# Memory attention, the state of the next chunk: the kept part scaled on ScalarE and added on VectorE

**Trace summary.** The page is one execution under the profiler, slowest core; times in us unless marked ns, Lnnn a source line. Parts: engine busy times, 40 slices in busy tenths (PEclk is TensorE's granted clock), DMA queues, the critical chain, the costliest instruction groups (busy, mean ns, idle before and its releaser), DMA issues. The chain is left out here.

```text
span 759.1 us, 15272 instructions
## 1 busy us (share of the span) xinstructions
PE 656.5 (86%) x5531; PEld 576.5 (76%) x5531; DVE 570.5 (75%) x1395; ACT 430.2 (57%) x1094; POOL 247.0 (33%) x206
## 2 busy tenths in 40 slices
PE   5449969999696899999999999999986489699996
PEld 2138969898585788989888898989864378689985
DVE  0878848883378989899898989987857689487851
ACT  1516545753255867687776768775632555457550
POOL 0033453032311526161543625161421244511302
PEclk9759999999799999999999999999997599889998
DMA  9949726070422214325141523405033545333400
GB/s 343 446 151 363 259 71 248 9 241 26 132 82 88 84 29 137 117 84 168 56 168 33 163 85 113 140 2 180 17 112 134 171 146 198 132 118 143 136 11 35
DMA packets 63586, 101.97 MB, mean 134 GB/s; under 512 B 8200, under 2 KB 50336, under 8 KB 63392
## 3 DMA queue, kind: packets, MB, share of 16 engines
q1 hardware_dynamic: 51536, 83.01, 31.9%
q0 software_dynamic: 3840, 10.49, 4.2%
q10 hardware_dynamic: 8144, 7.61, 3.3%
HBM read 87.31 MB, written 22.16 MB: 144 GB/s over the span
## 5 line engine op out<-in xcount | busy, mean ns | idle before, releaser
L544 DVE SCALAR_TENSOR_TENSOR moe_hidden_low<-ps,moe_hidden_high 128x256 fp32r<-128x256 f32 x128 | 54.0, 422 | 39.6 <-issue 18.4
L726 PE MATMUL ps<-moe_normedT_high,weights_high_up 128*128 128x320 f32 x252 | 82.5, 327 | 1.5 <-DVE moe_hidden_low L544 1.3
L727 PE MATMUL ps<-moe_normedT_low,weights_high_up 128*128 128x320 f32 x252 | 79.3, 315 | 0.0
L728 PE MATMUL ps<-moe_normedT_high,weights_low_up 128*128 128x320 f32 x252 | 79.2, 314 | 0.0
L726 PE MATMUL ps<-weights_high_down,moe_hidden_high 128*128 128x256 f32 x256 | 73.4, 287 | 0.0
L728 PE MATMUL ps<-weights_high_down,moe_hidden_low 128*128 128x256 f32 x256 | 71.6, 280 | 0.0
L727 PE MATMUL ps<-weights_low_down,moe_hidden_high 128*128 128x256 f32 x256 | 71.4, 279 | 0.0
L640 ACT CAST weights_high_down<-weights_raw_down 128x256 fp32r<-128x256 f32 x96 | 35.0, 407 | 39.5 <-PE ps L728 32.9
L680 ACT ACTIVATE moe_shared<-ps 128x64 f32<-128x64 f32 x128 | 28.8, 225 | 48.9 <-PE ps L728 28.4
L1247 POOL TENSOR_TENSOR weights_raw_up<-weights_raw_up,att_AB 128x1024 f32<-128x1024 f32 x8 | 17.6, 2196 | 114.0 <-DVE att_ENDS L1457 114.0
L726 PEld LDWEIGHTS ps<-moe_normedT_high,weights_high_up 128*128 128x128 f32 x252 | 49.3, 196 | 3.5 <-issue 1.9
(11 more groups left out here) (326 smaller groups left out, 2005.4 us busy)
## 6 DMA issues: line engine op xcount, KB each, us to landing
weights_raw_up<-in_w SPq DMA_DIRECT2D x16, 1024.0 KB
weights_raw_down<-in_w SPq DMA_DIRECT2D x16, 1024.0 KB
first_xt<-in_xT SPq DMA_DIRECT2D x8, 1024.0 KB, 7.4
weights_rows<-x SPq DMA_DIRECT2D x8, 1024.0 KB, 5.5
out_x<-weights_rows SPq DMA_DIRECT2D x8, 1024.0 KB, 4.5
weights_rows<-x ACTq DMA_DIRECT2D x7, 1024.0 KB, 5.5
att_AB<-decays_row SPq DMA_DIRECT2D x32, 129.0 KB, 2.9
att_eta<-rates_row SPq DMA_DIRECT2D x8, 512.0 KB, 3.9
```

The lines of the kernel that those rows point to most:

```text
L544: v.scalar_tensor_tensor(hidden_low[i][:, f, :], ps[:, 2 + (KF * i + f) % 3, WHOLE[i]], 0.0, hidden_high[i][:, f, :].bitcast(F32), ALU.max ...
L726: mm(dst, high_l, high_r, start=start, stop=False)
L727: mm(dst, high_l, low_r, start=False, stop=False)
L728: return mm(dst, low_l, high_r, start=False, stop=stop)
```

**Old kernel.**

| | us |
|---|---|
| median of three runs | 760.24 (759.68 to 760.70) |
| the profiled execution: its own time / its span | 760.91 / 759.1 |
| TensorE matmul busy over the span | 656.5 (86%) |
| VectorE / ScalarE / GpSimd busy | 570.5 / 430.2 / 247.0 |
| one step of the attention, 394.30 to 439.00 | 44.70 |
| in it, TensorE busy / VectorE / ScalarE / GpSimd | 43.84 / 40.45 / 33.48 / 18.63 |
| granted TensorE clock in that step | 1.00 of full speed |

**Reference program.**

```python
for c0 in range(0, S, CHUNK):          # CHUNK = 128, S = 1024
    g = grad_fn(W_state, k[:, sl], v[:, sl]) * GRAD_SCALE   # of |silu(k W1') W2' - v|^2
    g = g * minimum(MAX_GRAD_NORM / norm(g), 1.0)
    def step(Sm, Wm):                  # for each token of the chunk
        Sm = eta * Sm - theta * g
        Wm = (1.0 - alpha) * Wm + Sm
    # Wtraj: Wm after each token
    h = silu(einsum('btd,btod->bto', q[:, sl], W1t))
    outs.append(einsum('bto,btpo->btp', h, W2t))
out = concatenate(outs) @ Wo.T
out = out * rsqrt(mean(out * out) + EPS) * norm_g
return out * (hidden @ gW.T + gb)
```

**Change tried.** The old state's part in the new one is split. Its diagonal part (what is kept) is made by eight ScalarE instructions from `state` into `kept_state`, in two groups of four; VectorE adds it to the PSUM result and writes the new `state`. The cross term (S into W) stays on TensorE with `MIX` cut to 64 columns, and each product reads 64 rows and writes 64. ScalarE puts W2 of two sequences side by side in `w2_own`, so that four transposes replace eight; the two copies of the new state out of PSUM on ScalarE go. On TensorE `second_hidden` stands ahead of `mean_rates`, and the router's logits stand around `retrieve` and `gram` in place of around `queries`; ScalarE's and VectorE's parts of the logits move likewise. The decay rows get one more column.

```diff
             def new_state(c, par):            # TensorE
...
                 for b in range(B):
                     dst = wide(C)[:, b, :]
-                    mm(dst, MIX[:, b, :], state[par][:, b, D:3 * D], start=True, stop=False, skip_group_check=True)
                     mm(dst[:, 0:D], KM[:, b, :, :].rearrange("p a n -> p (a n)"), grad_w1[:, b, :],
+                       start=(b % HALF == 0), stop=False, skip_group_check=True)
+                    mm(dst[:, D:P], hid_m[:, b, :, :].rearrange("p a n -> p (a n)"), grad_w2[:, b, :],
                        start=False, stop=False, skip_group_check=True)
...
+                for i in range(HALF):
+                    for n, own, other in SIDES:
+                        b = n.start + i
+                        last = mm(wide(C)[own, b, :], MIX[other, b, :], state[par][other, b, D:3 * D], start=False,
+                                  stop=True, skip_group_check=True)
                 last.then_inc(state_made, 1)
-            def turn_state(st):
-                for b in range(B):
-                    cols = slice(D, 3 * D) if b < HALF else slice(0, 2 * D)
-                    last = nc.tensor.transpose(wide(C)[:, b, :], st[:, b, cols], t["ident"][:])
+            def turn_state(c):
+                pe.wait_ge(w2_own_ready, c + 1)
+                for i in range(HALF):
+                    last = nc.tensor.transpose(wide(C)[:, i, :], w2_own[:, i, :], t["ident"][:])
...
             def step(c, par, first):          # TensorE
...
                     turn_result(c - 1, 1)
+                second_hidden(c, par, first)
                 mean_rates(c + 1)
-                second_hidden(c, par, first)
                 gates(c + 1, 0)
                 new_state(c, par)
                 second_scores(c, par)
                 gates(c + 1, 1)
-                pe.wait_ge(state_copied, 2 * c + 2)
-                turn_state(state[1 - par])
+                turn_state(c + 1)
+                if not first:
+                    logit_products(c - 1)
                 retrieve(c, par)
                 gram(c + 1)
+                if not first:
+                    logit_turn(c - 1)
                 gates(c + 1, 2)
                 outputs(c, 0)
                 gates(c + 1, 3)
                 keys(c + 1, 1 - par)
-                if not first:
-                    logit_products(c - 1)
                 queries(c + 1, 1 - par)
-                if not first:
-                    logit_turn(c - 1)
                 hidden(c + 1, 1 - par, False)
...
+            def new_state(c, par):            # VectorE, between key_taps 2 and second_scores
+                dve.wait_ge(state_made, c + 1)
+                dve.wait_ge(state_scaled, B * c + B)
+                v.tensor_tensor(state[1 - par][:, :, D:3 * D], wide(C), kept_state[:], ALU.add).then_inc(state_added, 1)
...
+            def scaled_state(c, par, batches):    # ScalarE, 0-3 ahead of gradients, 4-7 behind kv_projection
...
+                for b in batches:
+                    s.activation(kept_state[:, b, :], state[par][:, b, D:3 * D], ACT.Copy,
+                                 scale=AB_ends[:, b, CH:CH + 1]).then_inc(state_scaled, 1)
+            def own_w2(st):
+                for n, own, other in SIDES:
+                    last = s.copy(w2_own[own, :, other], st[own, n, 2 * D:3 * D])
+                last.then_inc(w2_own_ready, 1)
             def new_state(c, par):            # ScalarE
-                act.wait_ge(state_made, c + 1)
-                new = wide(C)
-                s.copy(state[1 - par][:, HALF:B, 0:D], new[:, HALF:B, D:P])
-                s.copy(state[1 - par][:, :, D:3 * D], new).then_inc(state_copied, 1)
+                act.wait_ge(state_added, c + 1)
+                own_w2(state[1 - par])
                 for n, own, _ in SIDES:
-                    last = s.copy(read_w[own, n, 0:D], new[own, n, D:P])
+                    s.copy(read_w[own, n, 0:D], state[1 - par][own, n, 2 * D:3 * D])
```

More of the change, by code:

```diff
@@ L987, in __init__ @@
         self.b_ae, self.b_gt, self.w_o, self.mean = sb("b_ae", [P, 1]), sb("b_gt", [P, H + D]), sb("w_o", [P, H]), sb("mean", [P, 2 * RATE_ROWS])
-        self.one_fold, self.fold_low, self.fold_high = (sb(n, [P, D]) for n in ("fold", "fold_low", "fold_high"))
+        self.one_fold = sb("fold", [P, D])
         self.read_w = sb("read_w", [P, B, P])
@@ L1006, in __init__ @@
             (self.b_ae[:], d["b_ae"]), (self.b_gt[:, H:], d["b_t"]), (self.b_gt[:, 0:H], d["b_g"]), (self.norm_g, d["norm_g"]),
-            (self.mean[:], d["mean"]), (self.one_fold[:], d["fold"]),
-            (self.fold_low[:], d["fold_low"]), (self.fold_high[:], d["fold_high"])]
+            (self.mean[:], d["mean"]), (self.one_fold[:], d["fold"])]
         for n, own, other in (slice(0, B // 2), slice(0, D), slice(D, P)), (slice(B // 2, B), slice(D, P), slice(0, D)):
@@ L1067, in memory_attention @@
     conv_kv, conv_q, b_ae, b_gt = (given.conv_kv, given.conv_vk), given.conv_q, given.b_ae, given.b_gt
-    fold, fold_low, fold_high = given.one_fold, given.fold_low, given.fold_high
+    fold = given.one_fold
     stats, moments, var_eps, rstd = sb("stats", [P, B, 6]), sb("moments", [P, B, 2]), sb("var_eps", [P, B]), sb("rstd", [P, B])
@@ L1076, in memory_attention @@
     rates, zeros = sb("rates", [B, 2, CH]), sb("zeros", [B, CH + 1])
-    decay, mixed, gain = sb("decay", [B, CH]), sb("mixed", [B, CH + 1]), sb("gain", [B, CH])
+    decay, mixed, gain = sb("decay", [B, CH + 1]), sb("mixed", [B, CH + 1]), sb("gain", [B, CH])
     theta_log = sb("theta_log", [P, B, D])
@@ L1088, in memory_attention @@
     spare = sb("spare", [P, 1])
-    KM, MIX = sb("KM", [P, B, 2, D]), sb("MIX", [P, B, P])
+    KM, MIX = sb("KM", [P, B, 2, D]), sb("MIX", [P, B, D])
+    kept_state, w2_own = sb("kept_state", [P, B, P]), sb("w2_own", [P, HALF, P])
     GATES, ENDS = two("GATES", [P, B, H + D]), two("ENDS", [P, B, 2])
@@ L1119, in memory_attention @@
     ae_made, ae_sig, rates_made, rates_read = (sem(n) for n in ("ae_made", "ae_sig", "rates_made", "rates_read"))
-    cleared, rates_cleared, rates_stored, keep_loaded, eta_loaded = (
-        sem(n) for n in ("cleared", "rates_cleared", "rates_stored", "keep_loaded", "eta_loaded"))
+    cleared, rates_stored, keep_loaded, eta_loaded = (
+        sem(n) for n in ("cleared", "rates_stored", "keep_loaded", "eta_loaded"))
     decays_made, decays_stored, ab_loaded = sem("decays_made"), sem("decays_stored"), sem("ab_loaded")
@@ L1134, in memory_attention @@
     hh_made, p2_ready, ret_made, ret_copied = (sem(n) for n in ("hh_made", "p2_ready", "ret_made", "ret_copied"))
-    state_made, state_copied, state_turned, w2_copied, gram_made, gram_copied = (
-        sem(n) for n in ("state_made", "state_copied", "state_turned", "w2_copied", "gram_made", "gram_copied"))
+    state_made, state_scaled, state_added, w2_own_ready = (
+        sem(n) for n in ("state_made", "state_scaled", "state_added", "w2_own_ready"))
+    state_turned, w2_copied, gram_made, gram_copied = (
+        sem(n) for n in ("state_turned", "w2_copied", "gram_made", "gram_copied"))
     o_made, o_squared, o_meaned, o_rs_ready, gated_ready = (sem(n) for n in ("o_made", "o_squared", "o_meaned", "o_rs_ready", "gated_ready"))
@@ L1142, in memory_attention @@
     mark_chain, marked = sem("mark_chain"), sem("marked")
-    b_halved = sem("b_halved")
     hid2_doubled = sem("hid2_doubled")
@@ L1187, in spread_rates @@
                 sp.dma_start(rates_dram[:, :, 1:].rearrange("i b t -> b i t"), rates[:, :, 1:]).then_inc(rates_stored, 16)
-                sp.wait_ge(rates_stored, 16 * c + 16)
+                sp.wait_ge(rates_stored, 16 * c + 48)
                 if c:
@@ L1195, in spread_decays @@
             def spread_decays(c):
-                sp.wait_ge(decays_made, 4 * c + 4)
+                sp.wait_ge(decays_made, 5 * c + 5)
                 if c:
                     sp.wait_ge(ab_loaded, 64 * c)
-                sp.dma_start(decays_dram[0, :, 0:CH], decay[:]).then_inc(decays_stored, 16)
+                sp.dma_start(decays_dram[0], decay[:]).then_inc(decays_stored, 16)
                 sp.dma_start(decays_dram[1], mixed[:]).then_inc(decays_stored, 16)
@@ L1204, in spread_decays @@
                     sp.wait_ge(qab_ready, c)
-                    sp.wait_ge(mix_ready, 2 * c)
+                    sp.wait_ge(mix_ready, c)
+                    sp.wait_ge(state_scaled, B * c)
                 for n, own, other in SIDES:
@@ L1211, in _ @@
             load_res(0)
[L1212 to L1216, removed]
+            sp.wait_ge(cleared, 2)
+            sp.dma_start(rates_dram[0, :, 0:CH], zeros[:, 0:CH]).then_inc(rates_stored, 16)
+            sp.dma_start(rates_dram[1, :, 0:CH], zeros[:, 0:CH]).then_inc(rates_stored, 16)
+            sp.wait_ge(rates_stored, 32)
             for n, s in moe.items():
@@ L1252, in mix @@
                     pool.wait_ge(state_made, c)
[L1253 to L1257, removed]
```

(75 more changed lines are left out.)

**Effect.** About level: a run takes 0.45% more time than it did.

The changed kernel takes 763.76 us (median; the kernel before has 760.24 over all its runs). The ratio is 1.0045, with a 95% interval of 1.0032 to 1.0059: it is slower by half a per cent. The profiled execution has a span of 760.8 us against 759.1; single executions of one kernel lie several microseconds apart (758.57 to 767.09 here), so the length of one step of the attention is the sharper measure. It is read from the issues of the result's store, one for each chunk.

A forecast was written before the change was run, and what follows sets the result against it. TensorE was taken to bound the attention's steps, busy 43.84 of 44.70 us. Per step -1.1 + 0.9 + 1.5 - 0.3 = +1.0 us, +6 for six, cut to about +3: 763.2 us, range 752 to 769.

The forecast's parts named there:

- The wait in front of the second layer: On TensorE, `second_hidden` waits about 1.3 us for ScalarE's copy to empty its PSUM banks, replacing 0.38: 0.9 us more a step.
- TensorE's smaller work: New state's products and transposes on TensorE: smaller products save about 0.7 us, four fewer transposes about 0.4; 1.1 a step.
- That this saving reaches the step: VectorE's add of some 1.2 us falls much into time it waited, ScalarE's extra copies mostly into waits; TensorE's 1.1 us counts.
- The logits' move: Logits' 1.08 us and transposes' 0.44 ahead of the last gates delay that chain: +1.5 us a step; chain itself loses 0.3.
- The whole: Sum for a full step +1.0 us, six steps +6; less the first step's gain and some slack, about +3 us.
- the first step: First attention step, without logits and without a result to copy: gives back about 1 us.
- The strongest way to the other side: ScalarE's copy and gate chain have unseen slack: seven steps give 13 us less at best, likelier 8, 752 us; faster 0.33.

**Why the prediction was right, and where its sum was not.**

The change made the kernel slower, by 3.5 us, and the main cause is one swap of order on TensorE: `second_hidden`, the products in front of the `silu` with which a chunk is read out, ahead of `mean_rates`, the products that average the next chunk's rates. `second_hidden` writes the PSUM banks that ScalarE empties only then, so TensorE stands still for 1.37 us in each step, where the rates' products used to fill most of that time and 0.38 us was left. With that swap alone undone the kernel took 757.65 us instead of 763.76, and with that swap alone put into the kernel before it took 765.09 instead of 760.24. (A step below is one chunk of the attention: 43.57 us before, 44.16 after.)

- **The wait in front of the second layer** was forecast at 1.3 us in place of 0.38, 0.9 more a step. The trace shows 1.37 in place of 0.38, and the stretch is 0.98 us longer. Right. That the rates come 2.7 us later in the step costs TensorE nothing beyond it in the changed kernel: the whole loss stands ahead of the gates, and between there and the last gates TensorE has no new wait. VectorE has one, of 0.59 us ahead of `att_hid_ab`, but still waits 1.10 us for TensorE at the last gates. In the kernel before, the same swap cost 1.13 us a step, 0.14 more than the waits' difference; there TensorE's transposes of the new state also came to wait for ScalarE's copies of it, which the change removes.
- **TensorE's smaller work** was forecast at 1.1 us a step; it is 1.21: 0.76 from the new state's products, 0.45 from the transposes. The eight cross products of 64 rows and 64 columns take 1.02 us, against some 1.8 (eight of 24 products in 5.39 us) for the full ones. The Trainium skill, "TensorEngine Tiling (Array Packing)", section "Theoretical Speedup", gives up to 2x where one dimension is 64, and more where both are; this trace has 1.8 / 1.02 = 1.8, with both at 64. Nearly all of it comes with the 64 rows: the eight products of 64 rows and 128 columns right behind take 1.09 us in the same trace (398.42 to 399.51).
- **That this saving reaches the step** was the step of the prediction that failed. VectorE's new add was said to fall into time in which it waited. It did, and used that time up. VectorE reads the gates out of PSUM in four parts, and in the code TensorE's transposes of the keys wait for the third read, since they write the bank that it empties. In the kernel before, VectorE waited 1.26 us for TensorE ahead of that read, and the transposes started 0.67 us after its end (two rows of VectorE, one of TensorE):

```profile
398.48 1.22 DVE L1549 TENSOR_TENSOR att_hid<-ps,att_M 128x1024 f32<-128x1024 f32 x1 [1.26 <-PE ps L2138]
...
407.41 0.82 DVE L1466 TENSOR_TENSOR att_GATES<-ps,att_b_gt 128x640 f32<-128x640 f32 x1
408.90 1.03 PE L2040 MATMUL ps<-ident,weights_raw_down 128*128 128x128 f32 x8
```

With the split alone they start 0.15 us after it, so 0.52 of the 0.67 us was slack. From these rows follows an estimate: 1.26 + 0.52 us of slack, less 1.22 for the add, 0.14 for the copy of the decay's last column and 1.21 by which TensorE arrives earlier, leaves -0.79. Measured with the split alone: TensorE stands idle 0.46 us for that read, the transposes start 0.65 us later in the step than its smaller work allows, and the step is 43.11 us instead of 43.57 - 1.21 = 42.36, so 0.75 of the 1.21 us are lost. (VectorE's wait of 0.87 us ahead of the fourth read lies behind this point and does not count.) With VectorE relieved of 1.03 us of other work as well the step fell to 42.38 us (753.49 us for the kernel), and VectorE waited 0.23 us ahead of the add, where the estimate gives 1.03 - 0.79 = 0.24; the same relief in the kernel before gave nothing (761.14 us against 761.01).

- **The logits' move** was forecast to cost 1.5 - 0.3 = 1.2 us a step. The mechanism was seen rightly: the logits' products now delay the last gates, the way from there through VectorE and ScalarE to the next projection shortens by only 0.36 us, and TensorE waits three times behind them (0.57, 0.42, 0.38). The wait of 0.41 us for VectorE's copy of the logits goes with the move, which the prediction counted only in its way to the other side. The size was too large: putting the logits back brought 0.51 us a step (763.76 to 760.33 us), and in the kernel with the rates first the move cost 0.13, and no time that can be measured (757.65 against 758.10). The transposes were counted with the 0.44 us that their row shows, of which most runs under the next products; the next product starts 0.19 us after them. And the delay costs only as far as VectorE would not have come late by itself: from the last gates' first product to the transposes of the keys TensorE takes 1.87 us in the changed kernel, but 2.15 with the logits put back, and 2.49 with the logits and the rates put back.
- **The whole**: the sum of +1.0 us a step, +6 for six steps, was taken down to +3 us by hand, for the first step and for slack not seen. The first step gave nothing back: from TensorE's transposes of x at its start to the next ones it takes 41.51 us instead of 40.79, and the one behind it 43.72 instead of 44.34. The measured +0.59 a step is -0.46 (split) + 0.13 (logits) + 0.92 (second layer) in that order of adding, and -1.05 (44.70 to 43.65) for the split if it comes after the second layer's wait, since that wait gives VectorE part of its slack back. The terms do not add independently. That 763.2 us lies so near 763.76 is luck: the split was counted at -1.1 and gave -0.46, the logits at +1.2 and cost +0.13.
- **The strongest way to the other side**, ScalarE's copy early enough, did not happen; the copy ended at 388.17 in the step shown, 1.2 us after the last of the transposes whose result it copies (386.94). It started at 387.17, right behind ScalarE's sigmoids, so putting it ahead of them could win some 0.2 us at most; that was not tried. The copy's own 1.00 us stays in the way.

The Trainium skill, "Perfetto Trace Analysis", section "Identifying the Most-Contended Engine", would have one judge TensorE by its weight loads (and by its share of peak arithmetic, not worked out here) and VectorE by its occupancy. In a step of the kernel before that is 38.03 / 43.55 = 87% against 39.36 / 43.55 = 90%, which names VectorE; relief of VectorE by 1.03 us gave nothing there. Occupancies this close did not settle which engine held the step; the waits in front of the instructions did.

**What to carry to other kernels.**

Where two engines are each busy for some 90% of a loop or more, work taken off one and put on the other gains only up to the point where the other's waits are used up: find the point where the giver needs the receiver's result, add up the receiver's waits ahead of it and the time by which that result was ready too early, and take from them both the added work and the time by which the giver now comes earlier. A change of order on an in-order engine is best priced by when the bank that the moved work writes is emptied, not by what the moved work takes. And a change made of several moves is worth trying move by move: here one move worth 0.46 us a step, one that cost 0.92 and one that hardly counted behind the first came out as a small loss.

**What the runs showed of the hardware.**

ScalarE copies of 64x256 fp32 elements took longer out of SBUF, where the new state now lies, than out of PSUM. The changed kernel's row, then the row of the same copy before, from the groups of instructions (count, busy us, mean ns):

```profile
L1859 ACT COPY att_read_w<-weights_raw_up 64x256 f32<-64x256 f32 x2 | 0.8, 405 | 0.0
```

```profile
L1842 ACT COPY att_read_w<-ps 64x256 f32<-64x256 f32 x2 | 0.7, 370 | 0.0
```

That is 405 against 370 ns; the source's rows also lie further apart now, so which of the two counts is open. The scalings of 128x128 start 0.29 us apart (four in 1.26 us from the first start to the last end) though each lasts 0.39.
